# The last batch's routing inside the expert parts of a hybrid attention, expert and Mamba layer

## The diff under test

The last batch's routing is cut behind its normalization. Attention and Mamba end with the normal rows in SBUF; turning, logits, choice, counting, placing, weighing, scatter, padding and the final tables happen in the expert block behind them, beside its first tiles. These first tiles, 8 in the first part and 5 in the second, are ones that earlier batches have filled: two batches for the first part, for which a first level of full tiles and an earlier table are new (computed in attention's last batch), four batches for the second part, whose table of Mamba is rotated by three more DVE instructions. Semaphores of the first expert part are now cleared by SyncE at Mamba's start. The vectors, the scatter and the matmuls of the routing are the same in number, but Mamba's logits of the last batch are now computed in the token-major form that attention uses. Cut to its core:

```diff
+LEVELS = (1,) + DONE_AT
+HEAD_OF_ONE, HEAD_OF_TWO = 8, 5
...
-        way.begin(sems, ctx, x, B, [misc[1], misc[0]], misc[0], attnT, level_at=DONE_AT)
+        way.begin(sems, ctx, x, B, [misc[1], misc[0]], misc[0], attnT, level_at=LEVELS)
...
             keep(B - 1)
-            way.finish_sp(sp)
             sp.wait_ge(kept, 16 * B)
...
-            way.scatter(pool, B - 1, (B - 1) % 2)
...
-            way.turned_out(act, B - 1)
-            way.ratios(act, B - 1)
...
+                if b == B - 1:
+                    way.find_tiles(dve, 1)
                 group(b, NH // 4 - 1)
+                if b == B - 1:
+                    way.read_tables(dve, O)
...
-            way.choose(dve, B - 1)
-            way.place(dve, B - 1, (B - 1) % 2)
-            way.weigh(dve, B - 1, (B - 1) % 2)
-            way.find_pads(dve)
-            way.find_tiles(dve, len(DONE_AT))
-            way.read_tables(dve, misc[0])
...
                 turn_heads(b, NH // 4 - 1, more)
+                if b == B - 1:
+                    way.widen_tables(pe, O, 1)
...
-            pe.wait_ge(wo_evac, 2 * B)
-            way.turn(pe, B - 1, (B - 1) % 2)
-            way.logits(pe, B - 1)
-            way.count(pe, B - 1)
-            way.widen_tables(pe, misc[0], 1)
...
+    def scatter_last(self, pool, r, par, go_on):
+
+        pool.wait_ge(self.slot_ready, r + 1)
+        pool.wait_ge(self.row_ready, 2 * (r + 1) + (2 * QT if go_on else 0))
+        self._tick(0)
+        for c in range(2):
+            for i in range(QT):
+                pool.indirect_dma_start(out=self.xs, out_offset=bass.IndirectOffsetOnAxis(ap=self.slot_now[par][:, c, i:i + 1], axis=0),
+                                        in_=self.xh[par][:, i, :], in_offset=None).then_inc(self.scattered, 16)
+
+    def last_landed(self, pool):
+        pool.wait_ge(self.scattered, 16 * 2 * QT * B)
+        pool.wait_ge(self.pads_in, 16 * E)
+        pool.wait_ge(self.tables_ready, 2)
...
-        sp.wait_ge(self.pads_in, 16 * E)
...
                 for w, w_dram in zip(weights, weights_in):
                     sp.dma_start(w[:, e], w_dram[(e + loaded_first) % E].rearrange("(c p) f -> p c f", p=P)).then_inc(w_in, 16)
+                if e == 2:
+                    way.finish_sp(sp)
...
+            load_again(0, 0)
+            way.scatter_last(pool, r, last_par, first > 0)
             for n in range(LB):
+                if n == head - LB:
+                    way.last_landed(pool)
                 turn_over(n, n, 0, 0 if n else None)
+            if head == 2 * LB:
+                way.last_landed(pool)
...
-            nc.scalar.preload_act_table(ACT.Silu)
...
+            nc.scalar.preload_act_table_set(LN_EXP)
+            way.turned_out(act, r)
             copy_x(0, 0)
+            way.ratios(act, r)
+            nc.scalar.preload_act_table(ACT.Silu)
...
+            way.choose(dve, r)
+            way.place(dve, r, last_par)
+            way.weigh(dve, r, last_par)
+            way.find_pads(dve)
             gated(0, 0)
-            for n in range(1, LB):
-                gated(n, n % 2)
-                known(n - 1, n - 1, 0)
-                put_out(0, n - 1, (n - 1) % 2, n - 1)
+            known(0, 0, 0)
+            put_out(0, 0, 0, 0)
+            gated(1, 1)
+            way.find_levels(dve, levels)
+            known(1, 1, 0)
+            put_out(0, 1, 1, 1)
+            gated(2, 0)
+            way.find_cells(dve, levels)
+            way.read_tables(dve, out_p[0], loaded_first, first + head)
+            known(2, 2, 0)
+            gated(3, 1)
+            put_out(0, 2, 0, 2)
...
+                if isinstance(t, int) and t == 0:
+                    pe.wait_ge(way.placed, r + 1)
+                if isinstance(t, int) and t == 2:
+                    pe.wait_ge(way.tables_ready, 2)
...
+            way.turn(pe, r, last_par, ready=True)
+            way.logits(pe, r)
             turn_x(0, 0, 0, 0)
+            way.count(pe, r)
             gate_up(0, 0)
...
+                    if isinstance(t, int) and t == 2:
+                        pe.wait_ge(y_ready, 1)
+                        way.widen_tables(pe, out_p[0], 2)
...
+            for used in clear:
+                sp.sem_clear(used)
...
             keep(B - 1)
-            way2.finish_sp(sp)
             sp.wait_ge(kept, 16 * B)
...
             pool.wait_ge(t_stored, 16 * INSIDE)
-            way2.scatter(pool, B - 1, (B - 1) % 2)
...
-            way2.turned_out(act, B - 1)
-            way2.logits_out(act, B - 1)
-            way2.ratios(act, B - 1)
...
+                            way2.rotate_tables(dve, LOADED_FIRST, AHEAD_OF_TWO, AHEAD_OF_TWO + HEAD_OF_TWO)
...
-            way2.choose(dve, B - 1)
-            way2.place(dve, B - 1, (B - 1) % 2)
-            way2.weigh(dve, B - 1, (B - 1) % 2)
-            way2.find_pads(dve)
-            dve.wait_ge(t_known, INSIDE)
-            dve.wait_ge(t_out, INSIDE)
-            way2.find_tiles(dve, len(FULL_AT))
-            way2.read_tables(dve, pp, LOADED_FIRST)
...
-            pe.wait_ge(way2.both_ready, B - 1)
-            way2.turn(pe, B - 1, (B - 1) % 2)
-            way2.logits_by_expert(pe, B - 1)
-            way2.turn_logits(pe, B - 1)
-            count(B - 1, tile_step(B, 0))
-            way2.widen_tables(pe, pp, 2)
```

More of the change, by code:

```diff
@@ L791, in __init__ @@
         self.pads = sb("pads", [P, E], I32)
-        self.router_in, self.step_end, self.pads_ready, self.pads_in = (
+        NL = len(LEVELS)
+        self.xh = first.xh if first else [sb(f"xh{i}", [P, QT, HX]) for i in range(2)]
+        self.slot_now = first.slot_now if first else [sb(f"slot_now{i}", [P, 2, QT], I32) for i in range(2)]
+        self.tick = first.tick if first else sb("tick", [P, 2])
+        self.levels = first.levels if first else sb("levels", [P, NL, E])
+        self.tiles_to = first.tiles_to if first else sb("tiles_to", [P, 1 + NL, E])
+        self.cell = first.cell if first else {name: sb(f"cell_{name}", [P, NL, E])
+                                              for name in ("count", "ends", "starts", "off", "own")}
+        self.found = first.found if first else {name: sb(f"found_{name}", [P, 1]) for name in ("off", "expert", "none", "row", "shift")}
+        self.wide = self.tcmp[:, MTILES - 2 * MTILES // E:, :].rearrange("p a b -> p (a b)").rearrange("p (k t) -> p k t", k=2)
+        self.router_in, self.step_end, self.pads_ready, self.pads_in, self.cells_ready, self.tables_wide, self.tables_ready = (
             keep_sems.enter_context(nc.semaphore(f"{tag}_{name}"))
-            for name in ("router_in", "step_end", "pads_ready", "pads_in"))
+            for name in ("router_in", "step_end", "pads_ready", "pads_in", "cells_ready", "tables_wide", "tables_ready"))
+        self.plans, self.ends_done = 0, 1
         self.nc, self.eps, self.xs = nc, eps, xs
@@ L807, in rows_of, with begin @@
         return QT * (r % self.depth)
-    def begin(self, sems, ctx, x, depth, turn_banks, logit_bank, xT=None, level_at=(), full_first=False, count_bank=None):
+    def begin(self, sems, ctx, x, depth, turn_banks, logit_bank, xT=None, level_at=(), by_expert=False, count_bank=None):
         nc = self.nc
@@ L822, in begin @@
         self.count_bank = logit_bank if count_bank is None else count_bank
-        self.x, self.depth, self.level_at, self.full_first = x, depth, level_at, full_first
-        self.plans, self.ends_done = 0, 1
-        NL = len(level_at)
+        self.x, self.depth, self.level_at = x, depth, level_at
         self.stats_ = sb("stats", [P, QT, 6])
@@ L832, in begin @@
         self.shift = sb("shift", [P, QT])
[L833 to L836, removed]
+        self.small(sb)
         self.xT = sb("xT", [P, HC, S]) if xT is None else xT
[L838 to L856, removed]
+        self.lgT = sb("lgT", [E, S]) if by_expert else None
         self.stat_done = sem("stat_done")
@@ L878, in begin, with begin_last, sb, sem @@
         self.level_kept = sem("level_kept")
-        self.cells_ready = sem("cells_ready")
-        self.tables_wide = sem("tables_wide")
-        self.tables_ready = sem("tables_ready")
+    def begin_last(self, sems, ctx, turn_banks, bank, go_on):
+        nc = self.nc
+        def sb(name, shape, dt=F32):
+            return ctx.enter_context(nc.sbuf_tensor(f"{self.tag}_last_{name}", shape, dt))
+        def sem(name):
+            self.used.append(sems.enter_context(nc.semaphore(f"{self.tag}_last_{name}")))
+            return self.used[-1]
+        self.used = []
+        self.turn_banks, self.logit_bank, self.count_bank = turn_banks, bank, bank
+        self.small(sb)
+        self.xT = sb("xT", [P, HC, S])
+        if not go_on:
+            self.level_at = tuple(0 if at == B - 1 else None for at in self.level_at)
+            self.turned = sem("turned")
+            self.xT_ready = sem("xT_ready")
+            self.routed = sem("routed")
+            self.step = sem("step")
+            self.both_ready = sem("both_ready")
```

(122 more changed lines are left out.)

## The program it belongs to

```python
# 8 batches of 512 tokens, H = 256; experts: E = 8, F = 512, 2 experts per token
x = x + attention(layernorm(x))
x = x + experts(layernorm(x))
x = x + mamba(layernorm(x))
x = x + experts(layernorm(x))

def experts(x):
    top_vals, top_idx = top_k(x @ router_w, 2)
    importance = softmax(top_vals)
    # expert e: (silu(x @ w1[e]) * (x @ w3[e])) @ w2[e], summed with importance
```

## Where the time went without the edit

| what | before |
| --- | --- |
| median of 3 runs | 2305.38 us (2303.01 to 2308.86) |
| the profiled execution | 2304.35 us, span 2302.4 us |
| busy over the span | PE 84%, DVE 56%, ACT 45%, POOL 32% |
| PE busy, granted clock, 800 to 820 / 820 to 840 / 840 to 860 us | 6.58 us, 0.51 / 0.85 us, 0.50 / 15.33 us, 0.80 |
| PE busy, granted clock, 860 to 880 us | 20.00 us, 1.00 (77 matmuls; one expert tile has 22) |
| PE busy, granted clock, 1940 to 1960 / 1960 to 1980 / 1980 to 2000 us | 7.40 us, 0.50 / 0.85 us, 0.50 / 15.40 us, 0.80 |
| f_hid (gating of a tile) on DVE | 0.688 us in the mean, x76 |

### Profiler output for the unedited kernel

How to read it: one execution, slowest core, us unless ns; L and a number is a source line. 1 busy time by engine, 2 the same in 40 slices (tenths; PEclk the granted TensorE clock), 3 DMA queues, 4 the chain that set the end, 5 groups by cost and what they waited for, 6 DMA issues and landing times. The chain is left out here.

```text
span 2302.4 us, 28630 instructions
## 1 busy us (share of the span) xinstructions
PE 1933.5 (84%) x8422; PEld 1069.7 (46%) x8423; DVE 1286.7 (56%) x2371; ACT 1035.9 (45%) x1829; POOL 737.6 (32%) x949
## 2 busy tenths in 40 slices
PE   2778878878888849957999898989798986599998
PEld 1334444445444426634455454444344543366665
DVE  4644654555545222211787888888897896222222
ACT  1134434334343412236677575867485763122222
POOL 0000110120101124424364554646343643344443
PEclk9689989989899969988999999999899998799999
DMA  4804053150440046355555555554245552642221
GB/s 145 164 2 93 20 112 67 46 112 31 81 93 30 29 161 173 46 151 167 152 150 158 149 163 149 157 155 128 87 148 151 157 164 67 207 119 42 46 44 22
DMA packets 173546, 249.62 MB, mean 108 GB/s; under 512 B 17872, under 2 KB 120592, under 8 KB 170256
## 3 DMA queue, kind: packets, MB, share of 16 engines
q1 hardware_dynamic: 142896, 203.64, 31.2%
q0 software_dynamic: 30528, 44.49, 9.9%
HBM read 188.21 MB, written 61.55 MB: 108 GB/s over the span
## 5 line engine op out<-in xcount | busy, mean ns | idle before, releaser
L2023 DVE TENSOR_TENSOR_SCAN ma_hs<-ma_dA,ma_dBx 128x1024 f32<-128x1024 f32 x128 | 310.1, 2423 | 0.0
L464 DVE TENSOR_REDUCE rowmax<-mx 128x1 f32<-128x384 f32 (+3 forms) x352 | 211.9, 638 | 149.6 <-PE mx L613 146.0
L392 ACT ACTIVATE probs<-sc 128x384 f32<-128x384 f32 (+1 forms) x384 | 184.1, 528 | 247.2 <-PE sc L644 245.4
L2188 PE MATMUL ma_yp<-ma_hC,cf 128*128 128x512 f32 x512 | 244.1, 599 | 0.0
L1344 DVE TENSOR_TENSOR f_hid<-f_gate,f_up_p 128x512 f32<-128x512 f32 x76 | 52.3, 688 | 302.1 <-PE f_up_p L1394 302.1
L2033 DVE TENSOR_TENSOR ma_hC<-ma_hs,ma_bC 128x1024 f32<-128x1024 f32 x128 | 155.8, 1217 | 87.6 <-issue 86.3
L611 PE MATMUL mx<-KS,QS 96*128 96x384 bf16 (+3 forms) x512 | 147.8, 335 | 66.4 <-DVE rowmax L464 58.5
L656 PE MATMUL O<-probs,V 128*32 128x512 f32 (+3 forms) x1024 | 161.8, 460 | 12.1 <-ACT probs L392 12.1
L1949 ACT ACTIVATE ma_dA<-ma_dt,ma_A 128x511 f32<-128x511 f32 x256 | 170.3, 715 | 0.3
L1185 POOL DMA_INDIRECT expert_rows_f<-f_xh,f_slot_now x128 | 141.3, 1104 | 44.3 <-issue 44.3
L2016 DVE TENSOR_TENSOR ma_dBx<-ma_dtx,ma_bB 128x1024 f32<-128x1024 f32 x128 | 153.9, 1203 | 1.5 <-PE ma_bB L2170 1.5
(11 more groups left out here) (276 smaller groups left out, 3527.5 us busy)
## 6 DMA issues: line engine op xcount, KB each, us to landing
ma_tw<-in_w_dram SPq DMA_DIRECT2D x204, 512.0 KB, 3.8
f_w<-in_w_dram SPq DMA_DIRECT2D x48, 512.0 KB, 5.1
qk_parts<-parts SPq DMA_DIRECT2D x8, 1536.0 KB, 6.1
f_xin<-expert_rows_f POOLq DMA_DIRECT2D x76, 132.5 KB, 2.4
ma_txin<-expert_rows_f SPq DMA_DIRECT2D x68, 132.5 KB, 3.9
QS<-qk_parts SPq DMA_DIRECT2D x16, 384.0 KB, 8.5
KS<-qk_parts SPq DMA_DIRECT2D x16, 384.0 KB, 10.3
QS<-qk_parts SPq DMA_DIRECT2D x16, 256.0 KB, 10.9
```

The lines of the kernel that those rows point to most:

```text
L392: nc.scalar.activation(probs[h % 4][:, c0:c1], sc[n][:, 0:c1 - c0], ACT.Exp, scale=HD ** -0.5).then_inc(exp_done, 1)
L464: nc.vector.tensor_reduce(rowmax[:, i, h:h + n], mx[u % 2][:, 0:n * (i + 1) * P].rearrange("p (h k) -> p h k", h=n), AX.X, ALU.max).then_i ...
L2023: nc.vector.tensor_tensor_scan(hs[n % 2][:, :, :].rearrange(flat), dA[n % AHEAD][:, :, :].rearrange(flat), dBx[n % 2][:, :, :].rearrange(f ...
L2188: last = nc.tensor.matmul(yp[:, c, :], ident, hC[n % 2][:, c, :], start=n == 0, stop=n == NS - 1)
```

## Forecast, written ahead of the run

Bound by a serial chain at both block ends, neither arithmetic nor bandwidth. Ends 26 + 24, less 19 in expert parts and 2.7 for rotating and clearing: about 28 us gained, 2277 us, range 2265 to 2291.

## Measured

New time over old: 0.9854, so faster.

| what | before | after |
| --- | --- | --- |
| median of 4 runs each | 2307.12 us (2303.01 to 2309.93) | 2272.64 us (2270.33 to 2276.42) |
| ratio of after to before | | 0.9854, 95% interval 0.9831 to 0.9876 |
| span of the profiled execution | 2302.4 us | 2268.2 us |
| first expert part, first weight DMA to Mamba's first ScalarE instruction | 835.61 to 999.33: 163.7 us | 802.42 to 974.56: 172.1 us |
| second expert part, first weight DMA to the end | 1975.65 to 2302.4: 326.8 us | 1930.16 to 2268.2: 338.0 us |

The kernel became faster by 1.5%, 34.2 us between the two traces. The first answer to the earlier trace rows is the timeline of the kernel after from attention's end into the first expert part; f_gate_p is the first matmul group of a tile.

The account below looks back on a forecast made before the run.

Parts of the forecast that it names:

- The first end: Attention's end into the first expert part: weights start at about 809.3 instead of 835.6, 26 us removed.
- a meeting of the engines of 5.7 us: Attention's end: the same 5.7 us of meeting as before still follows the block's end at about 803.5.
- The second end: Mamba's end: block starts at about 1951.3 instead of 1975.7, 4.3 us of meeting behind POOL's last addition; 24 us removed.
- What the parts give back: Both expert parts: later first gate, waits for VectorE and for tables cost 9.5 us each, 19 in all.
- The first gate: Start of each expert part: first gate about 11.5 us into the block, not 8.9, a loss of 2.6 us.
- The two gatings: Each expert part: tiles 0 and 1 put out before tiles 1 and 2 are gated; PE waits about 2 us each time.
- The wait of the third down projection: Each expert part: the third down projection waits for the tables, about 3 us.
- slack: Expert parts: scatter and pads go beside tiles and weight loads with time to spare, no cost counted.
- The two waits: Each expert part: PE waits for an output and a gating (0.69 us), about 2 us each time.
- clearing semaphores and rotating the tables: Clearing at Mamba's start allowed 2 us, without a profile row; rotating the tables costs 0.7 us.
- The rival: Four tiles of each part: gaps keep TensorE at 1.2 GHz, about 11 us instead of 5.7; time 2320 us; slower 0.05.

## Afterwards

### Why the prediction was right in its direction and range, and where its sum went wrong

**The main cause.** The kernel is faster because the last batch's scatter and its pads (rows of zeros behind each expert's rows) no longer stand between two blocks; the next block's tiles, filled by earlier batches, run while they are issued and land. When the first tile was made to wait until they had landed, the time was 2304.0 us and the ratio to the kernel before 0.9982 (0.9973 to 0.9992), against 0.9854 for the change. With choice, places, weights and tables finished ahead of the first tile, but the scatter beside the tiles, it was 0.9852 (0.9835 to 0.9868). Between these two the two expert parts together differ by 28.1 us; the change gained 34.2 us in the traces. About 5 us in each part are that the scatter lands later with weight loads beside it (below). What the scatter and the pads are worth singly no run shows.

**The first end: the step that missed.** The prediction took 26 us off attention's end, with a meeting of the engines of 5.7 us kept as a constant. That constant is the step that failed, for the 5.7 us fell away: the weights were issued at 802.42, 0.3 us behind the last normal row, and the stretch from normal rows to weights went from 32.95 to 0.29 us, 32.7 us less. The 5.7 us of the kernel before stood behind POOL's last instruction. With POOL made to arrive last at this end, by one small instruction without a DMA, the block started 5.1 us behind that instruction. The profile shows what fills the gap: an instruction of POOL's sequencer called DRAIN, 5.29 us long in the kernel before (830.06 to 835.35) and 4.64 us in the run with POOL last. In the changed kernel POOL has nothing to do at this end for 26.6 us, and its DRAIN of 4.64 us is over at 782.1, 20 us ahead of the block's end. What POOL does inside it no row shows.

**The second end: right.** The prediction took 24 us off Mamba's end, with POOL's last addition and a meeting behind it. From the last normal row to the weights it went from 33.74 (1941.91 to 1975.65) to 8.82 us (1921.34 to 1930.16): 24.9 us less. Here POOL still arrives last, and the meeting stays: its last addition landed at 1926.55, 2.2 us behind its issue as forecast, and the block started 3.6 us behind the landing, 3.19 us of it POOL's DRAIN.

**What the parts give back: the sum right, its terms not.** Forecast were 9.5 us in each part, 19 in all. Measured were 8.4 (163.7 to 172.1) and 11.3 (326.8 to 338.0), 19.7 in all. The first gate came 1.5 us later in the block in both parts, not 2.6. The two gatings that now wait until VectorE has put out the tile before cost 1.9 us each, as forecast. The wait of the third down projection for the last tables cost 2.1 and 2.4 us, not 3. The prediction gave the scatter and the loads slack; in the second part they had none, and its sixth tile lost another 4.5 us: its rows are loaded only when the last tables are read, TensorE waited 1.95 us for them, and the granted clock sank to 0.65 (1.0 being 2.4 GHz), so that a down projection took 3.60 us instead of 1.89. With the tables ahead of the tiles and the scatter ahead of POOL's fifth load of rows no tile behind the first waited for rows.

**The two waits were not loose change.** The prediction counted VectorE's new order, to put out a tile before it gates the next, as pure cost. With the old order put back TensorE was free of both waits, and nothing was won (ratio 0.9855), since the first tile's rows were then read 5.5 us later and POOL, whose loads and scatter stand behind that, fell behind.

**Landing beside the weights.** The last of the scatter's DMAs landed 3.0 us behind the start of its issue in the kernel before, with pads but no weights beside it, and 8.1 us with weight loads beside it, where the first tile had to wait for it. The Trainium skill, "DMA: Bandwidth & Descriptors", section "Issuing engines are not separate DMA queues", says that DMAs of different issuers share the same 16 DMA engines and interleave; the trace agrees, with these 3.0 and 8.1 us.

**Mamba.** The prediction allowed 2.7 us for clearing semaphores and rotating the tables. From Mamba's first instruction to its last output on VectorE it grew by 4.2 us (999.33 to 1932.82 before, 974.56 to 1912.25 after). In the six edits of the changed kernel, none of which touches Mamba, it grew by 1.5 to 3.8 us over the kernel before, so a part of the 4.2 may belong to this one execution. Clearing 30 semaphores held SyncE's first load back by 2.15 us, but the first of Mamba's 128 scans on VectorE stood only 0.5 us further behind Mamba's start than before (94.18 and 93.64 us; in the edits 0.0 to 2.1 us further), and the 33rd still 0.5. So the 2 us allowed for the clearing are not shown as a loss in this trace; the other 3.7 us came behind that scan, and how much of them is the rotation stays open.

**The sum.** By the traces, 32.7 + 24.9 - 19.7 - 4.2, and 0.5 us by which attention's end came earlier in this execution, make 34.2 us. Forecast were 28 us and a time of 2277 us; measured were 2272.6, inside the range of 2265 to 2291. The forecast was missed in the traces by about 6 us: 6.7 more at the first end, 0.9 at the second and 0.5 ahead of it, less 0.7 in the parts and 1.5 in Mamba. The rival, a TensorE kept at 1.2 GHz over four tiles of each part, did not come: while the tiles ran, the granted clock read 1.00 from 820 us on in the first part and from 1945 us on in the second, but for the stretch at the sixth tile (0.92 and 0.65), and only the first tile's gates took 3.8 and 3.4 us.

### What to carry to other kernels

When a block's tail is a serial chain, ask of each link whether the next block's first work needs its result: here the small vectors cost nearly the same in either place, and the issue and landing of scatter and pads were what had to run beside other work. Read a meeting of engines by who arrives last and by what its sequencer still has to do, not as a constant. Before an order between two engines is called a cost, look at which third engine's work it releases, as with the rows that POOL's loads waited for.

### What the runs showed of the hardware that was not expected

POOL, when it was the last engine at the end of a block, held the next one for 5.1 us behind a 0.19 us instruction without any DMA, 4.64 us of it a DRAIN of its sequencer; with VectorE last it was 0.3 us. A scatter DMA beside 512 KB weight loads landed 8.1 us behind the start of its issue, and 3.0 us without them. TensorE's granted clock sank to 0.65 over a window of four microseconds right after one wait of 1.95 us for rows; in the run with POOL last by one small instruction the same tile waited 1.14 us, and its down projection took 1.99 us instead of 3.60.
